# Three projections of a softmax layer issued whole instead of in two portions

## The chip, the cores and the metric

One Trainium2 chip, one kernel launch on all 8 of its cores. Each core works on its own: it holds one batch entry (1024 tokens of 256 features), computes everything that its own output needs, and writes 256 of the 1024 rows. The metric is the device time of the slowest core, in microseconds. The engines of a core are called by their names in the profile: PE (matrix multiply) with PEld (its weight loads), DVE (vector), ACT (scalar), POOL (GpSimd), SP (DMA issue).

## The reference

The input goes through six residual sublayers: a mixture of experts, a softmax attention, the same mixture again, a ternary feed-forward, an attention with squared scores, and the ternary feed-forward again. The change lies in the softmax attention. Cut to what matters:

```
q = rope(LN(x) @ wq.T + bq)           # 16 heads of 16
k = rope(LN(x) @ wk.T + bk)           # 4 heads of 16, each shared by 4 query heads
v = LN(x) @ wv.T + bv
scores = q . k * scale + tril(ones)   # the mask is added, so every key is seen
p = softmax(scores)
x = x + (p @ v) @ wo.T + bo
```

Because the mask only adds one, all 1024 keys count for every query, and each core computes the whole attention of its batch entry.

## The kernel before, in words

The tokens are worked in two halves of 512 columns. The normalized tokens, turned so that features lie on partitions, are in `XT` (f32, two feature halves of 128 by 1024 tokens). The rotation is folded into the weights `fold.WT` (f32). `Project.ORDER` lists six projections: for the first token half k, q of heads 0 to 7, q of heads 8 to 15, then the same three for the second half. Each is a matrix product over 256 features, so two f32 matmuls into one PSUM bank: d = 0 starts the sum, d = 1 ends it and signals `ready`. In the trace one such f32 matmul is two MATMUL records, so a portion is a group x2 and a whole projection a group x4. Then ACT writes the high f16 part with the bias (`high`, line 1314), DVE the rest (`low`, line 1319), and SP stores both to DRAM and reloads them into the stacked layouts `QS` and `KS` (`store`, `load`).

The first half's three projections run at the end of the layer before, as wholes (`project`, line 1326). The second half's three (numbers 3, 4, 5) run inside the softmax layer, in the stretch before its loop, by `part` (line 1334).

In that stretch PE goes through 44 slots (`AHEAD`): `maxima(a)`, one f16 matmul of 128 queries by 512 keys (line 1553), whose row maxima DVE takes with one reduction (line 1717). A slot needs one of the PSUM banks 6, 7 and 5, and waits until DVE has reduced the slot that used the bank before, so PE is at most three slots ahead of DVE. Between the slots, at fixed places by the slot number, PE does other work: two turns of the normalized tokens (after slots 3 and 4), projection 3 (after slot 7, its second portion after slot 9), `stack(3)` (after slot 12; it waits for the `low` of projection 3), projection 4 (after 15 and 17), projection 5 (after 20 and 22), and the values of four token tiles (after 25, 27, 29, 31). DVE goes through the same 44 slots in its own order and does `low` of projections 2 to 5 after slots 5, 11, 19 and 24. After slot 24 it also joins the maxima of the first head pair, which POOL splits (`parts`, from line 1756) and PE turns (line 1561).

Then the loop begins: 64 steps, each with two pairs of score matmuls (line 1575), two exponentials on ACT (line 1689), the product with the values (line 1590) and up to four further slots of maxima. All orders are written out by hand; each engine executes its own list strictly in order, and semaphores tie the lists together.

Of the kernel before, what the change touches and what calls it, by code (L numbers as in the profile page):

```python
# [1377 lines left out]
def softmax_attention(k, ctx, PS, C, L, KH, project, norm, QS, KS, VA, O, WQ, gate_up, squares, proj, X, XH, XL, out, dram, qk_parts, beside):  # L1378
# [146 lines left out]
    def tensor(pe):  # L1525
        def stack(j):
            kind, at, n = STACKS[j]
            dst = PS[:, STACK_BANKS[j], :]
            if j >= 2:
                pe.wait_ge(stacked, j - 1 if j == 2 else j)  # L1530
            if kind == "k":
                pe.wait_ge(part_low, part[n, KD] + 1)
                pe.matmul(dst, L["sel_k"][:, 0, at, :], KH[:, n, :], start=True, stop=False)
                pe.matmul(dst, L["sel_k"][0:KVD, 1, at, :], KL[:, n, :], start=False, stop=True).then_inc(stack_ready, 1)
            else:
                m, q = at // TPC, at % TPC
                pe.wait_ge(part_low, part[n, m] + 1)
                pe.matmul(dst, L["sel_q"][:, 0, q, :], QH[:, 2 * n + m, :], start=True, stop=False)
                pe.matmul(dst, L["sel_q"][:, 1, q, :], QL[:, 2 * n + m, :], start=False, stop=False)
                pe.matmul(dst, L["sel_t"][:, :], L["q_tiles"][:, n, :], start=False, stop=True).then_inc(stack_ready, 1)  # L1540

        def maxima(a):
            pe_, i, e, kh = slot_place(a)
            half, pair = pe_ // HPAIRS, pe_ % HPAIRS
            rows = slice(e * HALF, e * HALF + MROW)
            if (pe_, i, e, kh) in first_use:
                for stack_of, block in ((("q", pair, half), part[half, pair // TPC]), (("k", pair // 2, kh), part[kh, KD])):
                    if stack_of in STACKS:
                        pe.wait_ge(stacked, STACKS.index(stack_of) + 1)
                    else:  # L1550
                        pe.wait_ge(rows_loaded[block], LOADS)
            free(pe, ("max", a))
            pe.matmul(PS[:, bank["max", a], :], QS[rows, pair, half * CH + i * P:half * CH + (i + 1) * P],  # L1553
                      KS[rows, pair // 2, kh * CH:(kh + 1) * CH], start=True, stop=True).then_inc(a_ready, 1)
            if a in rows_after and a < NSLOTS - 1:
                turn_rows(rows_after[a])
# [40 lines left out]
        for a in range(AHEAD):  # L1597
            maxima(a)
            if a in (3, 4):
                if a == 3:  # L1600
                    pe.wait_ge(stacked, 2)
                norm.turn(pe, 1, a - 3)
            if a == 7:
                pe.wait_ge(norm.hi_ready, 2 * KD)
                pe.wait_ge(part_low, 1)
                project.part(pe, 3, 0)
            if a == 9:
                project.part(pe, 3, 1)
            if a == 12:
                stack(3)  # L1610
            if a == 15:
                pe.wait_ge(part_low, 2)
                project.part(pe, 4, 0)
            if a == 17:
                project.part(pe, 4, 1)
            if a == 20:
                pe.wait_ge(part_low, 3)
                project.part(pe, 5, 0)
            if a == 22:
                project.part(pe, 5, 1)  # L1620
            if 25 <= a < 33 and a % 2:
                t = TPC + (a - 25) // 2
                project.values(pe, t, t + 1)
# [182 lines left out]
    def sync(sp):  # L1806
# [56 lines left out]
        for p in range(2, NPAIRS):  # L1863
            max_rows(p)

    return Engines(tensor, scalar, vector, gpsimd, sync), Last(turn_o, normalize, norm_done, leveled)

# [1347 lines left out]
```

## Time and profile before

| | |
|---|---|
| runs before | 581.6, 636.04, 583.5 us; median 583.5 us |
| profiled execution, its own time | 581.94 us |
| its spans by core | 576.1 to 579.9 us (slowest: core 1) |
| busy on the page | PE 509.4, PEld 251.8, DVE 428.1, ACT 357.0, POOL 185.0 us |
| softmax layer's first DVE work on core 1 | 127.72 us |
| first exponential of the loop on core 1 | 168.81 us |

A row of a timeline gives start, duration, engine, line, operation, how many instructions were merged, and in brackets the idle time of that engine before it with what ended the wait.
### The profile page before, as it was taken

Reading aid. Unit: us, or ns where it says so; the run is one execution under the profiler, and the core shown is the slowest. Engines: PE = TensorE matmul, PEld = TensorE weight load, DVE = VectorE, ACT = ScalarE, POOL = GpSimd, SP = SyncE. Lnnn points to the kernel's source line nnn. Section 1 sums busy time; section 2 is a strip of 40 time slices with the busy share of each in tenths; the row PEclk is TensorE's granted clock in tenths of the full one; section 3 lists DMA queues with packets and bytes.
Section 4 is the critical chain, followed back from the end, with each engine's and each line's share of the span. In section 5 each row is a group of like instructions: output and inputs, shape, how many; then the busy total and the mean of one; then the engine's idle time right before and its main releaser. Section 6 shows DMA issues by size and latency. Waiting matters only on the chain. (4 is left out here: it accounts for less than half of the span.)

```text
span 579.6 us, 10279 instructions; the slowest of 8 cores (576.1 to 579.9 us)
## 1 busy us (share of the span) xinstructions
PE 509.4 (88%) x3814; PEld 251.8 (43%) x3814; DVE 428.1 (74%) x913; ACT 357.0 (62%) x528; POOL 185.0 (32%) x223
## 2 busy tenths in 40 slices
PE   0698999887989899999999997998988998999966
PEld 0444655542322223332323353644564554845544
DVE  3757789756898999999997637879876774673244
ACT  0637775533547787887887885673544876775724
POOL 1010100500017876676564510017603554100004
PEclk9879999996758999999999999999999999998979
DMA  8780000003320000000000000000005200000000
GB/s 217 227 260 5 0 1 2 0 16 90 103 74 2 1 1 2 1 2 2 1 3 3 1 1 1 1 1 1 1 1 129 108 2 0 1 1 2 3 0 18
DMA packets 16256, 18.63 MB, mean 32 GB/s; under 512 B 7960, under 2 KB 13752, under 8 KB 15952
## 3 DMA queue, kind: packets, MB, share of 16 engines
q1 hardware_dynamic: 14672, 17.26, 10.3%
q10 hardware_dynamic: 1536, 0.73, 0.5%
q8 instruction: 30, 0.49, 0.3%
q14 instruction: 18, 0.15, 0.1%
HBM read 16.34 MB, written 1.57 MB: 31 GB/s over the span
## 5 line engine op out<-in xcount | busy, mean ns | idle before, releaser
L1717 DVE TENSOR_REDUCE maxima<-banks 128x1 f32<-128x512 f32 x256 | 159.4, 682 | 13.4 <-PE banks L1553 11.9
L1689 ACT ACTIVATE pt<-banks 128x1024 f32<-128x1024 f32 x128 | 129.1, 1025 | 38.0 <-PE banks L1575 34.1
L1553 PE MATMUL banks<-k_stack,q_stack 48*128 48x512 f16 x256 | 88.0, 417 | 3.9 <-DVE maxima L1717 2.8
L1590 PE MATMUL banks<-pt,v_aug 128*32 128x256 f32 x1024 | 80.8, 396 | 0.1
L1575 PE MATMUL banks<-q_stack,k_stack 58*128 58x512 f16 x256 | 70.4, 396 | 0.0
L1553 PEld LDWEIGHTS banks<-k_stack,q_stack 48*128 48x128 f16 x256 | 21.1, 94 | 70.8 <-DVE maxima L1717 44.3
L1766 POOL TENSOR_TENSOR pt<-pt,own 128x512 f32<-128x512 f32 x32 | 40.7, 1279 | 20.6 <-ACT pt L1689 20.6
L660 PE MATMUL banks<-x_high,w 128*128 128x512 f16 x104 | 42.2, 406 | 3.6 <-DVE moe_s L756 3.6
L660 PE MATMUL banks<-x_low,w 128*128 128x512 f16 x104 | 42.0, 404 | 0.0
L2032 PE MATMUL banks<-x_high,w 128*128 128x512 f16 x104 | 39.4, 379 | 1.6 <-DVE w_gate_up L2124 1.6
L2032 PE MATMUL banks<-x_low,w 128*128 128x512 f16 x104 | 39.4, 379 | 0.0
L1590 PEld LDWEIGHTS banks<-pt,v_aug 128*32 128x32 f32 x1024 | 21.6, 109 | 39.1 <-issue 28.2
L963 PE MATMUL banks<-x_high,wq_ternary 128*128 128x512 f16 (+1 forms) x88 | 30.7, 358 | 2.6 <-DVE ff_h L1075 1.6
L1036 POOL TENSOR_TENSOR ff_ss<-ff_ss,ff_sq 128x512 f32<-128x512 f32 (+1 forms) x21 | 24.7, 1175 | 24.3 <-ACT ff_sq L1008 24.1
L963 PE MATMUL banks<-x_low,wq_ternary 128*128 128x512 f16 (+1 forms) x88 | 30.6, 358 | 0.0
L2092 ACT ACTIVATE w_gate_up<-banks 128x512 f32<-128x512 f32 x26 | 15.5, 596 | 24.4 <-PE banks L2032 24.2
L2052 PE MATMUL banks<-w,q_scale 128*128 128x256 bf16 x208 | 27.1, 273 | 3.7 <-DVE q_scale L2128 2.2
L756 DVE TENSOR_TENSOR moe_s<-banks,moe_s 128x512 f32<-128x512 f32 x26 | 17.8, 688 | 15.8 <-ACT moe_s L737 10.9
L1075 DVE SCALAR_TENSOR_TENSOR ff_h<-banks,ffn_scale,ff_s 128x512 f32<-128x512 f32 (+1 forms) x22 | 14.4, 653 | 20.1 <-PE banks L963 13.5
L682 PE MATMUL banks<-w,moe_h_halves 128*128 128x256 bf16 x208 | 27.1, 273 | 1.7 <-DVE moe_h_halves L760 1.5
L737 ACT ACTIVATE moe_s<-banks 128x512 f32<-128x512 f32 x26 | 15.2, 590 | 18.7 <-PE banks L660 18.7
L2124 DVE TENSOR_TENSOR w_gate_up<-banks,w_gate_up 128x512 f32<-128x512 f32 x26 | 17.9, 688 | 11.5 <-ACT w_gate_up L2092 7.8
(402 smaller groups left out, 1010.6 us busy)
## 6 DMA issues: line engine op xcount, KB each, us to landing
w<-in_w SPq DMA_DIRECT2D x3, 832.0 KB, 9.2
w_gate_up<-in_w_gate_up SPq DMA_DIRECT2D x1, 2048.0 KB, 10.8
v_aug<-in_zeros SPq DMA_DIRECT2D x4, 512.0 KB, 8.0
q_stack<-qk_parts SPq DMA_DIRECT2D x18, 64.0 KB, 2.2
w_proj<-in_w_proj SPq DMA_DIRECT2D x1, 1024.0 KB, 10.8
q_stack<-in_zeros SPq DMA_DIRECT2D x2, 512.0 KB, 6.5
k_stack<-qk_parts SPq DMA_DIRECT2D x12, 48.0 KB, 2.0
x<-in_x ACTq DMA_DIRECT2D x1, 512.0 KB, 7.6
```

The source lines that it names most:

```text
L660: mm = pe.matmul(PS[:, bank, :], w[:, d, cols], src[:, d, n * CH:(n + 1) * CH], start=(d == 0 and q == 0), stop=(d == 1 and q == 1))
L682: mm = pe.matmul(Y[:, j, :], HP[:, b, part, j * P:(j + 1) * P], W["w2"][:, c, :], start=(c == 0 and part == 0 and j % 2 == 0), stop=(c == ...
L963: mm = pe.matmul(PS[:, bank, 0:CH], GU[:, d, cols_at(off + c * P, P)], src[:, d, n * CH:(n + 1) * CH], start=(d == 0 and q == 0), stop=(d ...
L1036: pool.tensor_tensor(SS[:, n % 2, :], SS[:, n % 2, :], SQ[:, b, :], ALU.add).then_inc(ss_ready, 1)
L1553: pe.matmul(PS[:, bank["max", a], :], QS[rows, pair, half * CH + i * P:half * CH + (i + 1) * P], KS[rows, pair // 2, kh * CH:(kh + 1) * CH ...
L1575: pe.matmul(PS[:, 2 * j + e, :], KS[rows, unit, s * P:(s + 1) * P], QS[rows, 2 * unit + j, half * CH:(half + 1) * CH], start=True, stop=Tr ...
L1590: mm = pe.matmul(PO[32 * g:32 * g + 32, cols], VA[:, ev % NKV, key_tile(r), :], PT[:, r % PT_BUF, g, cols], start=(st == 0 and piece == 0) ...
L1689: act.activation(PT[:, r % PT_BUF, 2 * j:2 * j + 2, :], PS[:, 2 * j:2 * j + 2, :], ACT.Exp).then_inc(exp_done, 1)
L1717: dve.tensor_reduce(M[:, p, e * TPC + i:e * TPC + i + 1, kh], PS[:, bank["max", a], :], X_AX, ALU.max).then_inc(max_done, 1)
L1766: pool.tensor_tensor(tile, tile, L["own"][:, :].unsqueeze(1).broadcast_to([P, GRP, P]), ALU.mult).then_inc(own_masked, 1)
L2032: mm = pe.matmul(PS[:, bank, :], w[:, d, cols], src[:, d, n * CH:(n + 1) * CH], start=(d == 0 and q == 0), stop=(d == 1 and q == 1))
L2052: mm = pe.matmul(Y[:, j, :], HP[:, b, part, j * P:(j + 1) * P], W["w2"][:, c, :], start=(c == 0 and part == 0 and j % 2 == 0), stop=(c == ...
```

## The change

The three projections of the second half keep their first portion's place. The second portion moves from two slots later to right behind the first. Nothing is added or taken away: the same matmuls go to the same banks, and no wait is changed.

```
             if a == 7:
                 pe.wait_ge(norm.hi_ready, 2 * KD)
                 pe.wait_ge(part_low, 1)
                 project.part(pe, 3, 0)
-            if a == 9:
                 project.part(pe, 3, 1)
             if a == 12:
                 stack(3)
             if a == 15:
                 pe.wait_ge(part_low, 2)
                 project.part(pe, 4, 0)
-            if a == 17:
                 project.part(pe, 4, 1)
             if a == 20:
                 pe.wait_ge(part_low, 3)
                 project.part(pe, 5, 0)
-            if a == 22:
                 project.part(pe, 5, 1)
```

## Rows read from the trace of the kernel before

**Rows 1.** The page: busy time by engine, and the granted clock in 40 slices.
```profile
PE 509.4 (88%) x3814; PEld 251.8 (43%) x3814; DVE 428.1 (74%) x913; ACT 357.0 (62%) x528; POOL 185.0 (32%) x223
...
PEclk9879999996758999999999999999999999998979
```
**Rows 2.** Busy time by stretch, core 1: stretch, length, busy by engine, PEclk, DMA.
```profile
155.20:167.90 12.70, 10.32 (x33) 3.86 (x32) 12.00 (x27) 7.50 (x13) 1.37 (x6) 0.64 0.24 68
180.00:420.00 240.00, 225.74 (x1992) 93.02 (x1993) 205.46 (x435) 173.89 (x210) 126.39 (x143) 1.00 0.01 2
```
**Rows 3.** Timeline of PE, core 1, before the loop.
```profile
137.63 1.97 PE L1334 MATMUL banks<-x_turned,wqk_t 128*64 128x512 f32 x2
139.53 0.61 PE L1553 MATMUL banks<-k_stack,q_stack 48*128 48x512 f16 x2
...
145.28 2.08 PE L1334 MATMUL banks<-x_turned,wqk_t 128*128 128x512 f32 x2
147.28 0.61 PE L1553 MATMUL banks<-k_stack,q_stack 48*128 48x512 f16 x2
...
152.66 1.12 PE L1334 MATMUL banks<-x_turned,wqk_t 128*128 128x512 f32 x2
153.72 0.94 PE L1553 MATMUL banks<-k_stack,q_stack 48*128 48x512 f16 x3
```
**Rows 4.** Timeline of DVE, core 1, the same stretch.
```profile
140.18 1.29 DVE L1717 TENSOR_REDUCE maxima<-banks 128x1 f32<-128x512 f32 x2 [1.28 <-PE banks L1553]
...
143.43 0.73 DVE L1319 SCALAR_TENSOR_TENSOR k_low<-banks,bqk_t,k_high 64x512 f16<-64x512 f32 x1
...
145.08 1.89 DVE L1717 TENSOR_REDUCE maxima<-banks 128x1 f32<-128x512 f32 x3 [0.31 <-PE banks L1553]
147.92 1.29 DVE L1717 TENSOR_REDUCE maxima<-banks 128x1 f32<-128x512 f32 x2 [0.95 <-PE banks L1553]
...
151.68 0.74 DVE L1319 SCALAR_TENSOR_TENSOR x_low<-banks,bqk_t,x_high 128x512 f16<-128x512 f32 x1
152.34 3.09 DVE L1717 TENSOR_REDUCE maxima<-banks 128x1 f32<-128x512 f32 x5
```
**Rows 5.** PE and its weight loads, core 1, whole projections of the first half.
```profile
117.71 1.88 PE L1326 MATMUL banks<-x_turned,wqk_t 128*128 128x512 f32 x4
119.42 0.38 PE L670 MATMUL banks<-cwt,sel 128*128 128x512 bf16 x1
```
**Rows 6.** Granted clock by stretches of 2 us, core 1, columns as in rows 2.
```profile
138.00:140.00 2.00, 2.00 (x4) 0.10 (x2) 0.90 (x2) 0.00 (x0) 0.00 (x0) 0.50 0.30 88
140.00:142.00 2.00, 2.00 (x6) 0.40 (x5) 1.29 (x2) 0.09 (x1) 0.00 (x0) 0.61 0.35 97
146.00:148.00 2.00, 2.00 (x5) 0.29 (x4) 1.04 (x3) 0.00 (x0) 0.00 (x0) 0.50 0.47 128
152.00:154.00 2.00, 2.00 (x7) 0.50 (x6) 2.00 (x4) 0.18 (x1) 0.00 (x0) 1.00 0.61 183
176.00:178.00 2.00, 2.00 (x18) 0.53 (x12) 0.88 (x2) 0.69 (x1) 2.00 (x3) 0.50 0.01 2
```
**Rows 7.** First exponential of the loop, ACT timeline: core 1, core 4, core 5.
```profile
168.81 1.02 ACT L1689 ACTIVATE pt<-banks 128x1024 f32<-128x1024 f32 x1 [5.99 <-PE banks L1575]
167.00 1.02 ACT L1689 ACTIVATE pt<-banks 128x1024 f32<-128x1024 f32 x1 [7.09 <-PE banks L1575]
166.10 1.02 ACT L1689 ACTIVATE pt<-banks 128x1024 f32<-128x1024 f32 x1 [6.08 <-PE banks L1575]
```
**Rows 8.** First DVE work of the layer, DVE timeline: core 1, core 4, core 5.
```profile
127.72 0.17 DVE L446 TENSOR_TENSOR ln_softmax_w<-token_stats 128x4 f32<-128x4 f32 x1 [1.35 <-PEq L94]
124.66 0.17 DVE L446 TENSOR_TENSOR ln_softmax_w<-token_stats 128x4 f32<-128x4 f32 x1 [1.35 <-PEq L94]
126.62 0.17 DVE L446 TENSOR_TENSOR ln_softmax_w<-token_stats 128x4 f32<-128x4 f32 x1 [1.35 <-PEq L94]
```
**Rows 9.** Timeline of PE, core 4: the first portion of projection 5.
```profile
148.18 1.12 PE L1334 MATMUL banks<-x_turned,wqk_t 128*128 128x512 f32 x2
```

More of the change, by code:

```diff
@@ L1606, in tensor @@
                 project.part(pe, 3, 0)
-            if a == 9:
                 project.part(pe, 3, 1)
@@ L1613, in tensor @@
                 project.part(pe, 4, 0)
-            if a == 17:
                 project.part(pe, 4, 1)
@@ L1618, in tensor @@
                 project.part(pe, 5, 0)
-            if a == 22:
                 project.part(pe, 5, 1)
```

## The prediction

> **What bounds the kernel now.** I read the page first. PE is busy 88% of the span and DVE 74% [rows 1], but these are averages over stages. The granted clock has one deep dip, in slices 10 to 13 of 40, from 130 to 188 us, and the change lies in its first part. I then read busy time by stretch. From 155.2 to 167.9 us, between the last projection and the loop, DVE is busy 12.00 of 12.70 us; in the loop PE takes over with 225.74 of 240 us, at full clock [rows 2]. So what reaches the loop's start late is late to the end: behind it stands a long stage that is bound by PE and has no slack to give back.
>
> Last I read the timelines of PE and DVE side by side [rows 3, 4]. DVE reduces slots at one per 0.60 us where nothing holds it (five from 152.34 us are 3.09 us with the overlap of the last). It idles for PE 1.28 us before slot 8, 0.31 before slot 13 and 0.95 before slot 16 [rows 4]. PE is the slow one there because the clock is at 0.50, 1.2 GHz, from 138 to 140 and 146 to 148 us, and at 1.00 from 152 to 154 us [rows 6]. At 1.2 GHz a portion of projection 3 takes 139.53 - 137.63 = 1.90 us and one of projection 4 takes 147.28 - 145.28 = 2.00 us; at 2.4 GHz one of projection 5 takes 153.72 - 152.66 = 1.06 us [rows 3]. PE can be three slots ahead, which is 3 x 0.60 = 1.8 us of DVE's work. A portion is just covered by that or not quite; a whole projection at 1.2 GHz is not covered.
>
> **The change, part by part.** All three edits are the same move, and no DMA, no wait and no other queue's instruction is in it. A whole takes less than two portions. Each portion behind an f16 slot shows its first weight load: a whole of the first half at 2.4 GHz, its load out of sight, took 119.42 - 117.71 = 1.71 us [rows 5], so a portion alone would be 0.85 us at 2.4 GHz and 1.71 us at 1.2 GHz. So a portion of projection 3 exposes 1.90 - 1.71 = 0.19 us, one of projection 4 0.29 us, one of projection 5 1.06 - 0.85 = 0.21 us, and the whole exposes that once. I take wholes of 3.61, 3.71 and 1.92 us. The Trainium skill, page "TensorE: Matmul & The Clock Gate", section "Step-by-step: what each phase is for", says that PE pulls a weight load ahead of matmuls in flight. By that rule a portion would show no load, a whole would be just two portions as they stand, and the sum below would be larger by up to 0.7 us; a portion behind a slot does show the load in the rows, so the trace disagrees at that place.
>
> *Projection 3.* The whole runs from 137.63 to 141.24 us. Slot 8 follows; DVE gets it 0.65 us later, as it did before (139.53 to 140.18 us), so at 141.89 us. Before, DVE had reduced slots 8 and 9 under the second portion. Now slots 8 to 11 come in a row, 4 x 0.60 us, and `low` of projection 3, which is queued behind slot 11 on DVE, starts at 144.29 us and not at 143.43 us [rows 4]: **+0.86 us**. That ACT has the high part earlier is worth nothing, since this `low` waits for its place in DVE's queue. PE waits in `stack(3)` for it, with slots 13 and on queued behind; all of that starts 0.86 us later.
>
> *Projection 4.* Its start moves from 145.28 to 146.14 us, it ends at 149.85 us, and DVE gets slot 16 at 150.49 us, having finished slot 15 at about 147.7 us: an idle time of 2.8 us in one piece. Slots 16 to 19 are 2.4 us, so `low` of projection 4 starts at 152.9 us and not at 151.68 us [rows 4]. The delay is now 1.2 us, **+0.35 us** for this projection. The two slots that used to hide under its second portion are lost (1.2 us), but DVE had idled behind them anyway.
>
> *Projection 5.* PE may issue slot 20 once slot 17 is reduced, at 151.7 us, and starts the whole at about 152.2 us. With the clock at 1.00 there, as before [rows 6], it ends at 154.1 us, and slot 21 reaches DVE at about 154.5 us. DVE is through `low` at 153.55 us and slot 20 at 154.15 us: **+0.35 us** idle, where the row from 152.34 us has none. If the clock is at 0.50 there, the whole takes 3.71 us and DVE idles 2.4 us: this is the upper bound. The lower bound of all three is a gain of 0.7 us, the three exposed loads, if the slots ahead covered DVE each time.
>
> *What follows.* The sum is 0.86 + 0.35 + 0.35 = 1.56 us, at slot 24. From there to the loop DVE has work without pause but for waits on the same PE and POOL steps, which all come later by as much. SP stores and reloads projection 3 behind its `low`, 0.9 us later too, but what it loads is first needed by slot 34, at least 14 x 0.60 us behind the row from 152.34 us [rows 4] and so 17 us behind that `low`; the later stores and reloads in SP's queue move with their own `low`. ACT idles 5.99 us before its first exponential [rows 7], so it gives no cover and is no bound. I take the whole 1.5 us to the end. For the profiled execution this is 581.94 + 1.5 = 583.4 us. The runs shown are 581.6 and 583.5 us beside one of 636.04 us, their median is 1.6 us above the profiled one, and the middle of the two close ones is 582.5 us; with 1.5 us I say **584.0 us**.
>
> **The rivals.**
>
> *A, the clock rises sooner, and it ends faster.* The place is the whole of projection 4. Before and at the rise between 140 and 142 us PE was busy 2.00 of 2.00 us [rows 6]; a whole is 3.7 us of unbroken work. If the clock is at 1.00 from the beginning of projection 4, it takes 1.92 and not 3.71 us, and DVE gets slot 16 2.0 us earlier than in my forecast: 582.0 us. If projection 3 gets it too, its `low` is not late but 1.0 us early, and the time is 580.0 us. The Trainium skill, same page, section "HAM oscillation — how this bites in real kernels", advises to do a contraction's pieces in a row so that PE stays at full clock, which is this rival. Against it: the total of PE's work does not grow, the split portions leave PE full too (2.00 of 2.00 us from 146 to 148 us, at 0.50) [rows 6], and the new pause while PE waits for DVE at slots 19 and 20 is a reason for a lower clock. It decides from where the clock rises before 147 us. For it also speaks the spread of cores: from the layer's first DVE work to the first exponential, core 5 needs 166.10 - 126.62 = 39.48 us, core 1 168.81 - 127.72 = 41.09 us, core 4 167.00 - 124.66 = 42.34 us [rows 7, 8]. The same program thus varies by 2.9 us, and I find nothing but the clock's steps that differs. Chance 0.16.
>
> *B, projection 5 falls into the low clock, slower.* After projection 4 PE now waits for DVE for about 1 us. If the clock doesn't rise, the third term is 2.4 us and not 0.35 us: +3.6 us, 586.1 us. It decides from where PEclk is still 0.50 at the start of projection 5. Against it: on five of eight cores (2 to 6) both portions of projection 5 stand with 1.12 us, as the first on core 4 [rows 9], so the rise came well before them. Chance 0.16.
>
> *C, the delay is given back.* The loop's first steps run at 0.50 on every core, until about 178 us on core 1 [rows 6]. If the rise there comes at the same moment whatever the work, or a core before the loop is held by something that does not move, nothing is left: 582.5 us. I find no wait on a DMA or on ACT that could do it. Chance 0.15.
>
> *D, over 2%.* This would need 11.7 us. The one thing of that size is the low clock lasting far into the loop, where PE has 225.74 of 240 us [rows 2]. Nothing in the change reaches there. Chance 0.01; as much for a gain of that size.
>
> **How the numbers follow.** Forecast 0.51, A 0.16, B 0.16, C 0.15, and 0.02 beyond. The forecast's own range is 582.8 to 585.2 us (the sum from 0.9 to 2.2 us over 582 to 583 us). With B's 586.1 us, half of A and the 1.9 us between the close runs the range is 580.8 to 587.0 us. About 2% is what a measurement of this kernel tells from no change, and all named cases lie within 0.7% of before. So faster 0.01, same 0.97, slower 0.02.
>
> **What would show it.** Line 1334 stands as three groups x4 of about 3.6, 3.7 and 1.9 us, and its busy time falls. DVE has an idle time of about 3.0 us before slot 8, 2.8 us before slot 16, and 0 to 0.4 us before slot 21. `low` of projection 3 starts 0.9 us later, counted from the layer's first DVE work. From that to the first exponential core 1 needs 42.6 us and not 41.09 us, and the eight cores move by 1.5 us on average. The loop and all behind it keep their length. I am wrong if a whole at 1.2 GHz takes clearly more or less than 3.7 us, if the granted clock between 137 and 155 us changes its pattern on most cores, or if the loop itself gets longer or shorter by more than 1 us.

## The result, and the profile after

The changed kernel takes 586.15 us (median of 7 runs, 585.35 to 616.31), the kernel before 583.5 us. The ratio of the two is **1.0073**, with a 95% interval from 1.0046 to 1.0100: slower by 0.7%, about 4.3 us, well inside 2% and clear of no change. The profiled execution took 585.42 us, 3.5 us over the one before. (Both kernels have executions in which a die is disturbed; ratios and core statistics here leave them out.)

The page of the changed kernel gives the busy time by engine and the granted clock in 40 slices.

```profile
span 583.6 us, 10261 instructions; the slowest of 8 cores (579.0 to 583.6 us)
...
PE 511.4 (88%) x3796; PEld 252.1 (43%) x3814; DVE 427.9 (73%) x913; ACT 356.8 (61%) x528; POOL 184.9 (32%) x223
...
PEclk9879999996557999999999999999999999999979
```

Busy times are those of [rows 1] within 2 us, so nothing was added (18 of PE's matmul records are missing on this core: x3796 beside x3814 weight loads). The clock's dip is two tenths deeper in its second slice and one in its fourth. The spans of the cores, with their mean clock:

```profile
core 0: 580.2 us, clock 0.954
core 1: 583.1 us, clock 0.940
core 2: 583.1 us, clock 0.946
core 3: 579.9 us, clock 0.954
core 4: 583.6 us, clock 0.940
core 5: 579.2 us, clock 0.954
core 6: 579.0 us, clock 0.954
core 7: 583.1 us, clock 0.945
```

There are two kinds of core: about 579 to 580 us, and 583 us. Before, all lay between 576.1 and 579.9 us. Timeline of PE in the changed kernel, core 1, which answers to [rows 3]:

```profile
136.81 3.67 PE L1334 MATMUL banks<-x_turned,wqk_t 128*64 128x512 f32 x4
140.42 0.69 PE L1553 MATMUL banks<-k_stack,q_stack 48*128 48x512 f16 x3
141.68 0.39 PE L1553 MATMUL banks<-k_stack,q_stack 48*128 48x512 f16 x1 [0.57 <-DVE maxima L1714]
142.28 0.39 PE L1553 MATMUL banks<-k_stack,q_stack 48*128 48x512 f16 x1 [0.21 <-DVE maxima L1714]
144.21 0.59 PE L1533 MATMUL banks<-k_high,sel_k 74*128 74x512 f16 x1 [1.55 <-DVE k_low L1319]
...
145.69 3.78 PE L1334 MATMUL banks<-x_turned,wqk_t 128*128 128x512 f32 x4
149.41 1.03 PE L1553 MATMUL banks<-k_stack,q_stack 48*128 48x512 f16 x3
150.80 1.20 PE L1553 MATMUL banks<-k_stack,q_stack 48*128 48x512 f16 x2 [0.36 <-DVE maxima L1714]
151.93 3.78 PE L1334 MATMUL banks<-x_turned,wqk_t 128*128 128x512 f32 x4
155.64 1.03 PE L1553 MATMUL banks<-k_stack,q_stack 48*128 48x512 f16 x3
```

Each projection is one group x4. The distances between starts are 3.61, 3.72 and 3.71 us: the sizes forecast for 1.2 GHz, also for the third, which was forecast at 2.4 GHz. Between slot 10 and `stack(3)` PE pauses three times, for 0.57 + 0.21 + 1.55 = 2.33 us; then `stack(3)` (line 1533) runs at 1.2 GHz, its first matmul 0.59 us long. In the kernel before, the same core paused once there, for 1.91 us, and the same matmul took 0.38 us, at 2.4 GHz:

```profile
144.31 0.38 PE L1533 MATMUL banks<-k_high,sel_k 74*128 74x512 f16 x1 [1.91 <-DVE k_low L1319]
```

It was at 0.38 us on six of the eight cores before (not on 4 and 6), and is at 0.58 or 0.59 us on all eight now. DVE of the changed kernel, core 1, which answers to [rows 4]:

```profile
140.93 2.48 DVE L1714 TENSOR_REDUCE maxima<-banks 128x1 f32<-128x512 f32 x4 [2.85 <-PE banks L1553]
143.33 0.73 DVE L1319 SCALAR_TENSOR_TENSOR k_low<-banks,bqk_t,k_high 64x512 f16<-64x512 f32 x1
...
145.41 1.89 DVE L1714 TENSOR_REDUCE maxima<-banks 128x1 f32<-128x512 f32 x3 [0.74 <-PE banks L1553]
150.05 2.48 DVE L1714 TENSOR_REDUCE maxima<-banks 128x1 f32<-128x512 f32 x4 [2.75 <-PE banks L1553]
152.45 0.74 DVE L1319 SCALAR_TENSOR_TENSOR x_low<-banks,bqk_t,x_high 128x512 f16<-128x512 f32 x1
...
156.28 2.48 DVE L1714 TENSOR_REDUCE maxima<-banks 128x1 f32<-128x512 f32 x4 [2.49 <-PE banks L1553]
```

DVE waits 2.85, 2.75 and 2.49 us, once for each whole, and 0.74 us behind `stack(3)`, where it waited 0.31 us before [rows 4]. Core 3, a fast core, has the third at 2.4 GHz and waits 0.26 us for it:

```profile
151.94 1.98 PE L1334 MATMUL banks<-x_turned,wqk_t 128*128 128x512 f32 x4
```

```profile
154.28 2.48 DVE L1714 TENSOR_REDUCE maxima<-banks 128x1 f32<-128x512 f32 x4 [0.26 <-PE banks L1553]
```

The granted clock on core 1, columns as in [rows 2] (PEclk is the third from the right):

```profile
142.00:144.00 2.00, 0.45 (x2) 0.09 (x1) 2.00 (x5) 0.00 (x0) 0.00 (x0) 1.00 0.00 0
144.00:146.00 2.00, 1.79 (x6) 0.54 (x7) 1.25 (x3) 0.60 (x1) 0.00 (x0) 0.51 0.20 50
...
148.00:150.00 2.00, 2.00 (x5) 0.13 (x3) 0.00 (x0) 0.49 (x1) 0.00 (x0) 0.50 0.41 119
...
152.00:154.00 2.00, 2.00 (x3) 0.97 (x4) 1.79 (x3) 0.00 (x0) 0.00 (x0) 0.50 0.31 88
154.00:156.00 2.00, 2.00 (x4) 0.26 (x4) 0.00 (x0) 0.26 (x1) 0.00 (x0) 0.50 0.37 131
...
180.00:420.00 240.00, 225.72 (x1992) 91.05 (x1985) 204.97 (x434) 171.84 (x205) 125.29 (x141) 0.99 0.01 2
```

In [rows 6] the clock is at 1.00 from 152 to 154 us; here it is at 0.50. From 142 to 144 us it is still at 1.00, and it has fallen when `stack(3)` begins at 144.21 us. The stretch from 180 to 420 us holds the same work as in [rows 2].

From here on times are counted on each core from the layer's first DVE work (line 446), since that moment itself varies by 4 us between cores. The table has the means of all eight cores in each kernel's profiled execution, read from the timelines of DVE and ACT: the start of `low` of projections 3, 4 and 5, the first exponential, and the length of the loop to its last exponential. The ratio is to the kernel before.

| kernel | low 3 | low 4 | low 5 | first exp. | loop | ratio, 95% interval |
|---|---|---|---|---|---|---|
| before | 15.81 | 23.81 | 27.53 | 41.20 | 169.9 | 1 |
| after | 16.40 | 25.30 | 30.22 | 44.16 | 170.5 | 1.0073, 1.0046 to 1.0100 |
| only3 | 16.23 | 24.91 | 28.86 | 42.72 | 170.1 | 1.0046, 1.0025 to 1.0066 |
| only4 | 15.83 | 24.18 | 27.90 | 41.30 | 170.2 | 1.0000, 0.9983 to 1.0017 |
| only5 | 15.70 | 23.32 | 27.19 | 41.19 | 169.9 | 1.0015, 1.0000 to 1.0030 |
| m34 | 16.39 | 25.21 | 29.77 | 43.60 | 170.5 | 1.0077, 1.0060 to 1.0095 |
| low_early | 14.66 | 25.02 | 30.41 | 44.30 | 169.6 | 1.0039, 1.0026 to 1.0053 |
| low_early_before | 15.19 | 23.82 | 27.72 | 41.50 | 171.0 | 1.0045, 1.0028 to 1.0061 |
| fill_after | 16.07 | 23.07 | 27.21 | 40.97 | 169.7 | 1.0015, 1.0003 to 1.0026 |
| fill12_after | 16.53 | 24.81 | 29.17 | 43.00 | 171.0 | 1.0059, 1.0041 to 1.0077 |
| fill_no12_after | 16.26 | 25.24 | 29.42 | 43.41 | 170.0 | 1.0034, 1.0013 to 1.0055 |
| fill_whole | 14.96 | 23.08 | 27.23 | 41.15 | 170.1 | 1.0031, 1.0013 to 1.0048 |
| fill_before | 14.99 | 20.99 | 24.71 | 38.44 | 170.9 | 0.9954, 0.9938 to 0.9971 |
| fill_more | 13.85 | 19.84 | 23.57 | 40.69 | 169.5 | 0.9991, 0.9974 to 1.0008 |
| fill_best | 13.41 | 19.41 | 23.13 | 37.03 | 171.7 | 0.9951, 0.9922 to 0.9981 |

The first exponential is 2.96 us later in the mean, and the mean span 3.0 us longer (578.4 to 581.4 us). The loop is 0.7 us longer as well, which comes back below; what lies ahead of the layer (0.7 us longer in the mean) and behind the loop (1.3 us shorter) holds nothing of the change. The loss before the loop arises in steps of 0.59 us up to low 3, 0.90 us up to low 4, 1.20 us up to low 5 and 0.27 us behind. The third step is really two: on five cores low 5 follows low 4 by 4.1 us, on three (1, 4 and 7) by 6.3 us, against 3.7 us before.

### The profile page after: what moved, and what is told of

It reads as the page before. It is cut to its first block and busy times, and to the rows that moved or that the text cites. A ratio compares the mean times of both kernels' runs of the same rounds, so it can differ in the third digit from the quotient of the medians.

```text
span 583.6 us, 10261 instructions; the slowest of 8 cores (579.0 to 583.6 us)
## 1 busy us (share of the span) xinstructions
PE 511.4 (88%) x3796; PEld 252.1 (43%) x3814; DVE 427.9 (73%) x913; ACT 356.8 (61%) x528; POOL 184.9 (32%) x223
## 5 line engine op out<-in xcount | busy, mean ns | idle before, releaser
L1553 PE MATMUL banks<-k_stack,q_stack 48*128 48x512 f16 x256 | 90.2, 428 | 5.0 <-DVE maxima L1714 4.2
L737 ACT ACTIVATE moe_s<-banks 128x512 f32<-128x512 f32 x26 | 15.2, 590 | 18.5 <-PE banks L660 18.5
```

## The experiments

**One projection at a time.** Each kernel is the one before with one or two of the three moves.

`only3`, `only4`, `only5`: one of these alone; `m34`: the first two.

```
-            if a == 9:
                 project.part(pe, 3, 1)
...
-            if a == 17:
                 project.part(pe, 4, 1)
...
-            if a == 22:
                 project.part(pe, 5, 1)
```

> Projection 3 whole, 4 and 5 in portions as before. Theory 1 (DVE's cover): the delay comes from the two slots that no longer hide under the second portion; it is a fixed term for each projection, so low of projection 3 starts 0.6 to 0.9 us later after the layer's first DVE work (before 15.8 us, mean of the cores), and the first exponential 0.9 us later (before 41.2 us, mean): ratio 1.001. Theory 2 (the clock): the pieces alone cost little, but each pause of PE before projection 4 and 5 leaves them at 1.2 GHz; here projection 5 is in portions, so no core shows the long idle of DVE of 2.5 us before slot 21, and the first exponential moves by 0.5 us or less.

> Projection 4 whole, 3 and 5 in portions. Theory 1: low of projection 4 starts 0.35 us later, the first exponential too (41.5 us). Theory 2: the second half of the whole is done at 1.2 GHz on more cores, and the pause behind it leaves projection 5's first portion at 1.2 GHz on some cores: the first exponential is 1 us later in the mean, and the stretch between low of 4 and low of 5 stays 3.7 us, since portions are covered by the slots ahead.

> Projection 5 whole, 3 and 4 in portions. Theory 1: 0.35 us later on every core. Theory 2: without a longer pause of PE before it, the clock has risen as before on five cores and comes during it on three, so the idle of DVE before slot 21 is 0 to 0.4 us on most cores, 1.5 us on the others; no core shows the 2.5 us of after. Mean of the first exponential 41.7 us.

> Projections 3 and 4 whole, 5 in portions. Theory 1: 0.86 + 0.35 = 1.2 us later, low of projection 5 at 28.7 us after the layer's first DVE work, on every core alike. Theory 2: projection 5 in the low clock costs the slots ahead nothing when it stands in portions (they cover 1.8 us), so the three slowest cores of after lose their 2.5 us and the spans of the cores lie within 2 us; mean of the first exponential 43 us. Both: the ratio is 1.003 and clearly under that of after, which is 1.0073.

Projection 3 alone costs 0.46%, far over the 0.1% expected; projection 4 alone costs nothing that can be measured, projection 5 alone 0.15%, its interval reaching down to nothing; 3 and 4 together cost as much as all three. By the ratio the three moves sum to 0.61%, which the intervals can't tell from the 0.73% of all three. By the first exponential, in one execution of each, they don't add up: 1.52, 0.10 and -0.01 us alone, 2.96 us together.

Moving projection 3 is enough to put `stack(3)` and all of projection 4 under the low clock: from `low` 3 to the start of projection 4 all eight cores of `only3` need 2.36 or 2.37 us, as in the changed kernel (before: 1.72 to 2.36 us, 2.0 us in the mean), and both portions of projection 4 take 2.07 or 2.08 us on all eight. On core 4 of `only3` projections 4 and 5, both in portions and untouched, run at 1.2 GHz throughout (groups x2 of 2.07 and 2.08 us); that core's first exponential is at 44.87 us where the others have 42.2 to 42.7 us. In `m34` three cores (0, 3 and 4) have both portions of projection 5 so. Theory 2 expected portions to be covered at 1.2 GHz, and theory 1 the same delay on every core. Neither is so. DVE on core 0 of `m34`:

```profile
153.41 0.74 DVE L1319 SCALAR_TENSOR_TENSOR x_low<-banks,bqk_t,x_high 128x512 f16<-128x512 f32 x1
154.07 0.68 DVE L1715 TENSOR_REDUCE maxima<-banks 128x1 f32<-128x512 f32 x1
155.54 1.29 DVE L1715 TENSOR_REDUCE maxima<-banks 128x1 f32<-128x512 f32 x2 [0.79 <-PE banks L1553]
158.09 1.29 DVE L1715 TENSOR_REDUCE maxima<-banks 128x1 f32<-128x512 f32 x2 [1.26 <-PE banks L1553]
...
159.37 0.74 DVE L1319 SCALAR_TENSOR_TENSOR x_low<-banks,bqk_t,x_high 128x512 f16<-128x512 f32 x1
```

The two waits are 0.79 + 1.26 = 2.05 us, and low 5 follows low 4 by 5.96 us. The whole on core 1 of the changed kernel has 6.31 us there. So of the 2.6 us over 3.7 us that the slow cores lose at projection 5, 0.35 us are the whole's and 2.2 us the clock's.

**The place in DVE's queue.** In the changed kernel, `low` of projection 3 goes up past three slots (`low_early`); in the kernel before, past one (`low_early_before`).

```
-            if a == 11:
+            if a == 8:
                 project.low(dve, 3)
```

(in `low_early_before`: `a == 10`)

> The changed kernel (all three whole), but on DVE the low part of projection 3 is done after slot 8 and not after slot 11. Theory 1 (the queue place): the whole's cost for projection 3 comes from this low part, queued behind four slots that arrive in a row. Moved up, it starts at 14.7 us after the layer's first DVE work (after: 16.4), the pause of PE before stack(3), 1.55 us, falls to 0.3 us or less, projection 4 starts at 17.1 us (after: 18.7, before: 17.5 to 18.5) and the first exponential is at 41.2 to 42.5 us in the mean (after 44.2). Ratio to before 1.000 to 1.003. Theory 2 (the clock gate alone, whatever the order): the long pieces at 1.2 GHz cost the same, and the first exponential stays above 43.5 us.

> The kernel before, but the low part of projection 3 after slot 10 and not slot 11. It starts 0.6 us earlier (15.2 us after the layer's first DVE work, mean of cores, and not 15.8), and stack(3) and projection 4 with it. Theory 1: the first exponential is 0.6 us earlier, 40.6 us. Theory A adds that a shorter pause before stack(3) makes the clock rise earlier on some cores: up to 1 us earlier, 40.2 us. Ratio 0.998 to 0.999.

`low_early` does start this `low` at 14.66 us, 1.7 us earlier, and the pause of 1.55 us right before `stack(3)` is gone. But projection 4 starts at 18.4 us in the mean and not at 17.1 us, only 0.4 us earlier than in the changed kernel, and the first exponential stays at 44.30 us, as theory 2 had it. Core 1, DVE and then PE at slot 12, shows why:

```profile
141.00 0.69 DVE L1714 TENSOR_REDUCE maxima<-banks 128x1 f32<-128x512 f32 x1 [2.99 <-PE banks L1553]
141.61 0.73 DVE L1319 SCALAR_TENSOR_TENSOR k_low<-banks,bqk_t,k_high 64x512 f16<-64x512 f32 x1
142.27 4.26 DVE L1714 TENSOR_REDUCE maxima<-banks 128x1 f32<-128x512 f32 x7
```

```profile
143.00 0.39 PE L1553 MATMUL banks<-k_stack,q_stack 48*128 48x512 f16 x1 [0.86 <-DVE maxima L1714]
```

DVE now works without a gap from 141.00 to 146.5 us, and PE waits for it. The wait behind the whole, 2.99 us, is the loss; the order of what follows can't repair it, as PE may run only three slots ahead. The term of 0.86 us was thus put down to the wrong cause, the place in the queue. The ratio, 1.0039, is nevertheless under that of the changed kernel. Over all executions the mean core is the same (581.0 us in both) and the slowest core 1.2 us shorter (582.9 for 584.1 us), so what is smaller is the spread of the cores.

The expectation for `low_early_before` fell as well: slower by 0.45% where 0.1 to 0.2% faster was expected. One core (1) has projection 5's portions at 2.07 and 1.77 us, and two (5 and 6) have loops of 174.4 and 174.5 us where the others have 169.6 to 170.0 us. The clock makes these loops long: on all cores PE waits for POOL inside the loop, 1.90 us on core 5 and 1.88 us on core 0, ending at about 197 us, and behind that pause the clock falls a second time on cores 5 and 6. Cores 5 and 0, columns as above:

```profile
195.00:200.00 5.00, 3.10 (x25) 0.88 (x21) 3.18 (x7) 2.87 (x4) 4.64 (x7) 0.71 0.00 1
200.00:206.00 6.00, 6.00 (x40) 1.71 (x36) 3.31 (x8) 1.72 (x3) 1.27 (x1) 0.50 0.01 3
```

```profile
200.00:206.00 6.00, 6.00 (x64) 1.93 (x56) 5.96 (x12) 4.75 (x5) 2.11 (x2) 1.00 0.01 3
```

No core of the kernel before has this second fall. In the changed kernel five have a part of it, which is where its loop is longer: cores 0, 1, 4 and 7 with loops of 170.6 or 170.7 us, and core 2 with 172.3 us, where the other three have 169.8 us. Why it meets some cores and not others the rows don't show. A shift of 0.6 us in one small instruction moved the time by 2.6 us, through the clock.

**Work in PE's pauses.** If PE's pauses keep the clock low, useless matmuls in them must bring it up, though they add work and remove no wait. The function `fill` is the same in all kernels, called behind the slots named. It writes 512 columns of a bank that is free there (3, later 4), and no value depends on it.

```
+        def fill(n, bank, cols=CH):
+            for _ in range(n):
+                pe.matmul(PS[:, bank, 0:cols], L["identh"][:, :], QH[:, 0, 0:cols], start=True, stop=True)
...
+            if a in FILL:
+                if a >= 15 and not filled:
+                    pe.wait_ge(stacked, 4)
+                    filled.append(a)
+                fill(FILL[a], 3 if a < 15 else 4, FCOLS)
```

The four kernels with a useless matmul behind slot 15 or later (`fill_after`, `fill_no12_after`, `fill_whole`, `fill_more`) thus have a wait on `stacked` that the others lack. It holds nothing up: in their timelines no useless matmul before the loop stands behind an idle time of PE.

`fill_after`: the changed kernel with `{10: 1, 12: 3, 18: 1, 19: 1}`. `fill12_after`: `{12: 3}`. `fill_no12_after`: `{10: 1, 18: 1, 19: 1}`.

> The changed kernel with six useless f16 matmuls of 128x512 in PE's pauses: one behind slot 10, three behind slot 12 (ahead of stack(3)), one each behind slots 18 and 19. No value depends on them. They add no dependency; low of projection 3 stays where it is. Theory A (the pauses keep the clock down): the rise comes before or within projection 4, no core has projection 5 at 1.2 GHz (no group x4 of 3.78 us at its place), and the first exponential comes at 42 us in the mean instead of 44.2: ratio 1.001. Theory B (only DVE's lost cover and the queue place count): the same as after or up to 0.5 us worse, 44.2 to 44.7 us, with three cores again over 45.5 us.

> The changed kernel with the three useless matmuls behind slot 12 alone, in the pause ahead of stack(3), 1.55 us in after. If this pause alone decides the clock of projections 4 and 5, the result is that of fill_after: projection 4 at 1.98 us on most cores, first exponential at 41.0 us in the mean. If the pauses behind slots 10, 18 and 19 count as much, projection 4 is at 1.98 us on some cores only and the first exponential comes at 42 to 43 us. Under the theory of DVE's cover alone: 44 us.

> The changed kernel with useless matmuls behind slots 10, 18 and 19 alone, none in the pause ahead of stack(3). With fill12_after (slot 12 alone: 43.0 us, ratio 1.0059) and fill_after (all: 41.0 us, 1.0015) it completes the four cases. If the one behind slot 10, just behind the whole of projection 3, is what keeps the engine's work unbroken until the clock rises, projection 4 is at 1.98 us on most cores and the first exponential at 41 to 42 us. If only the two pauses together decide, it stays at 43 to 44 us, ratio 1.006. In both cases those behind 18 and 19 keep projection 5 off 3.78 us on all cores.

`fill_after` behaves as theory A said. Six of eight cores have projection 4 at 1.98 us, none has 3.78 us at projection 5, and the first exponential comes at 40.97 us. Six added matmuls take 0.6% off the changed kernel (1.0073 to 1.0015). Three of them shorten the pause before `stack(3)` from 1.55 to 0.80 us. PE of core 0:

```profile
141.76 0.82 PE L1599 MATMUL banks<-x_high,identh 128*128 128x512 f16 x3
143.38 0.38 PE L1535 MATMUL banks<-k_high,sel_k 74*128 74x512 f16 x1 [0.80 <-DVE k_low L1319]
...
144.22 1.98 PE L1334 MATMUL banks<-x_turned,wqk_t 128*128 128x512 f32 x4
```

The clock there, in the same columns as above, on core 0:

```profile
144.00:146.00 2.00, 2.00 (x8) 0.68 (x4) 1.86 (x3) 0.60 (x1) 0.00 (x0) 1.00 0.38 96
```

and on core 1, the one core on which projection 4 still took 3.78 us:

```profile
144.00:146.00 2.00, 2.00 (x6) 0.72 (x3) 1.52 (x3) 0.60 (x1) 0.00 (x0) 0.50 0.38 100
```

The fill behind slot 12 alone did that on one core only, ratio 1.0059, and one core (0) was again at 3.78 us for projection 5. Slots 10, 18 and 19 alone brought projection 5 to 1.98 us on all eight cores but left projection 4 at 3.78 us on seven: the fills behind 18 and 19, between projections 4 and 5, guard projection 5. In the kernels that have them, 13 cores had projection 4 at 3.78 us and none of these had projection 5 there; without them it was three of six in the changed kernel. For projection 4 neither the fill behind slot 10 nor that behind slot 12 is enough. Whether both together are, or all four, these three kernels don't tell apart; nor could I see in the rows why cores with equal work differ. That stays open.

`fill_before`: the kernel before with `{1: 1, 3: 1, 4: 1, 6: 1, 12: 3}`. `fill_whole`: the changed kernel with the same and `{18: 1, 19: 1}`. `fill_more`: the kernel before with `{1: 2, 2: 1, 3: 2, 4: 2, 6: 2, 12: 4, 26: 3}` and one behind each of 33 to 43. `fill_best`: as `fill_more`, without 26 and 33 to 43.

> The kernel before with seven such matmuls in PE's pauses: one each behind slots 1, 3, 4 and 6, three behind slot 12. Theory A (the pauses lower the clock): the clock falls later than 131 us or rises before 140 us, the portions of projection 3 take 1.1 us and not 1.97, and the first exponential comes 2 us earlier than 41.2 us: ratio 0.996. Theory B: no change, or 0.3 us later where a useless matmul delays a slot.

> The changed kernel with the useless matmuls of fill_before (slots 1, 3, 4, 6 one each, 12 three) and one each behind slots 18 and 19. If the clock is at 2.4 GHz from projection 3 or 4 on as in fill_before, what is left between the two is the cost of a whole against portions at 2.4 GHz: 1.9 us against the 1.8 us of three slots ahead. Theory A: 0.3 to 0.5 us for each of projections 4 and 5, 0.4 to 0.9 us for projection 3, so the first exponential comes 1 to 1.8 us later than in fill_before (38.4 us), at 39.4 to 40.2 us; ratio to the kernel before 0.998. Theory B (the cost of the whole is DVE's cover whatever the clock): 3 us later than fill_before, 41.4 us.

> The kernel before with more useless matmuls: two behind slots 1, 3, 4 and 6, one behind 2, four behind 12, three behind 26, and one behind each of 33 to 43. Theory A: more cores keep 2.4 GHz from the layer's start as core 5 did in fill_before (first exponential 36.1 us), and the loop's first steps no longer run at 1.2 GHz: the loop is 1.5 to 3 us shorter than 170.9 us; ratio 0.990 to 0.994. Against it: where the clock stays at 1.2 GHz, a useless matmul of 0.43 us and a slot of 0.6 us with its load come close to DVE's pace, and the slots 33 to 43 take up to 2 us longer: ratio 0.997.

> The kernel before with the early useless matmuls of fill_more alone (two behind slots 1, 3, 4 and 6, one behind 2, four behind 12), none behind slots 26 and 33 to 43. If theory A holds and the late ones were the whole loss of fill_more, low of projection 5 starts 23.6 us after the layer's first DVE work in the mean, as there (fill_before 24.7, before 27.5), and the first exponential at 37.3 us and not 40.7 us: ratio 0.993, 0.2% under fill_before's 0.9954. If early useless matmuls at 1.2 GHz delay slots on the cores where the clock has fallen, the ratio is that of fill_before or up to 0.998.

`fill_before` is faster than the kernel before, by 0.46%: projections 4 and 5 are at 1.12 or 1.13 us a portion on all cores, and on cores 5 and 6 projection 3 is high too (1.07 us). The first portion of projection 4 on core 1, 2.08 us before [rows 3]:

```profile
144.09 1.13 PE L1334 MATMUL banks<-x_turned,wqk_t 128*128 128x512 f32 x2
```

`fill_whole` gives the price of a whole at 2.4 GHz, where both kernels have cores in the same state up to low 3. Its core 0 has low 3, 4 and 5 at 16.10, 22.56 and 26.68 us, core 1 of `fill_before` at 16.15, 22.15 and 25.88 us. The distances are 6.46 against 6.00 us and 4.12 against 3.73 us: a whole costs 0.46 and 0.39 us (with the two fills behind slots 18 and 19 in it; the five cores of the changed kernel with projection 5 at 1.98 us give 4.08 against 3.72 us, 0.36 us, without them). The ratio, 1.0031, missed the 0.998 expected. The means differ by 2.7 us, more than the 1 to 1.8 us expected, because five cores of `fill_whole` still have projection 4 at 3.78 us and none of `fill_before`. On three of them (1, 3 and 4) the clock had been high during projection 3 and fell in the pause behind it.

`fill_more` has the earlier clock, low 5 at 23.57 us, but then loses it: on six cores the useless matmuls behind slots 33 to 43 run at 1.2 GHz and set the pace, 18.5 or 18.6 us from low 5 to the first exponential where the two others have 12.9 us. The ratio is 0.9991 where 0.990 to 0.994 was expected. On core 0 (L1555 are slots, L1599 useless matmuls):

```profile
162.71 0.61 PE L1555 MATMUL banks<-k_stack,q_stack 48*128 48x512 f16 x1
163.25 0.61 PE L1599 MATMUL banks<-x_high,identh 128*128 128x512 f16 x1
163.79 0.61 PE L1555 MATMUL banks<-k_stack,q_stack 48*128 48x512 f16 x1
```

A slot takes 163.79 - 162.71 = 1.08 us there instead of DVE's 0.60 us. Without these, `fill_best` has the first exponential at 37.03 us, as worked out (37.3 us), 4.2 us before the kernel before. It has the lowest median, 578.08 us, and the ratio 0.9951 (0.993 expected); `fill_before` can't be told from it. The clock at the start of its stretch, core 0:

```profile
128.00:134.00 6.00, 5.73 (x27) 2.01 (x27) 3.20 (x5) 4.61 (x9) 1.84 (x4) 1.00 0.59 111
134.00:140.00 6.00, 4.99 (x19) 1.20 (x17) 5.92 (x10) 1.00 (x2) 0.00 (x0) 1.00 0.28 77
```

The profiled execution itself, 582.26 us, was hardly faster than the kernel before. Three of its cores (2, 6 and 7) lose the gain in a loop of 174.4 us, with the second fall of the clock told of above (from 194 to 202 us the clock is at 0.50 on core 2 and at 1.00 on core 0). Of eleven executions four took 580.8 to 583.0 us and seven 575.5 to 578.2 us. The mean core is 4.2 us shorter than before, the time by the ratio 2.9 us. The slowest core decides.

## Why the prediction was wrong

The time, 586.15 us, lies inside the range (580.8 to 587.0 us), and "within 2%" held. But the forecast was 1.5 us and the loss 4.3 us, almost three times as much; that it lies in the range is owed to rival B, which came to pass on three cores and had a chance of 0.16.

- **The size of a whole** was right: 3.61, 3.72 and 3.71 us at 1.2 GHz against 3.61 and 3.71 us, 1.98 us shown at 2.4 GHz. The busy time of line 1334, which was to fall, rose on core 1 from 10.66 to 11.23 us, as more of it ran at 1.2 GHz. The rule that the prediction cites beside these sizes has a condition in that section of the Trainium skill: the load is pulled ahead when the row groups don't conflict, or when it goes to the background weight buffer. In the rows the visible loads stand where a 128-row load follows 48-row slots; whether that condition was met there, no run here tells, so the prediction's "the trace disagrees" says too much.
- **Projection 3, +0.86 us**: 0.59 us in the mean, 0.71 us on core 1. The idle time before slot 8 was 2.85 us for 3.0 us. The cause named, `low` behind four slots in DVE's queue, was wrong (`low_early`); the cause is the wait itself, since the slots behind it come later with or without this `low`.
- **Projection 4, +0.35 us**: 0.90 us in the mean, and 0.87 us on core 1. Two things are in it. From `low` 3 to the start of projection 4 core 1 needs 2.36 us for 1.85 us before, since `stack(3)` and the slots behind it now run at 1.2 GHz; the prediction had this stretch move without growing, a clock term that it put at nothing (0.5 us on core 1, 0.36 us in the mean). From there to `low` 4 core 1 needs 6.76 us for 6.40 us, the 0.35 us forecast, but the mean is 0.5 us, as I took core 1's clock of before, where projection 4 was at 1.2 GHz anyway, for that of all cores. Cores 2, 3 and 5 had one of its portions partly or wholly at 2.4 GHz (groups of 1.61, 1.43 and 1.12 us for 2.08); in the changed kernel six of eight did the whole in 3.78 us.
- **Projection 5, +0.35 us, "with the clock at 1.00 there, as before"**: this is the step that failed, and the one that sets the slowest core. On five cores it held to the digit (4.1 - 3.7 us). On cores 1, 4 and 7 rival B happened, and cost 2.6 us where I had put 2.4 us. I had its place, its price and its sign; what I had wrong was its chance, 0.16. I held against it that five cores of before had projection 5 at 1.12 us a portion, and passed over the other three (0, 1 and 7), whose first portion took 1.55 to 1.62 us: there the clock rose only within it. One such core is enough, as the time is that of the slowest of eight. Over all executions 14 of 40 cores of the changed kernel have a span over 583 us, and none of 608 of the kernel before. With 14 in 40 a core, and cores independent of each other, the chance that at least one of eight has it is 1 - 0.65^8 = 0.97; each of the five executions had one to four. The mean core is 2.7 us longer (578.3 to 581.0 us), the slowest 3.7 us (580.5 to 584.1 us); the last microsecond is this spread. Core 2 reached 583.1 us another way, by a loop of 172.3 us.
- **What follows**: as forecast, nothing before or in the loop gave the delay back, and rival C did not come. But the loop did not keep its length: it is 0.7 us longer in the mean, 2.2 us on core 2, by the second fall of the clock. That the clock's pattern could change in the loop was in no term of the sum.
- **Rival A** and the advice of the Trainium skill, page "TensorE: Matmul & The Clock Gate", section "HAM oscillation — how this bites in real kernels", to run a contraction's pieces in a row so that the clock stays up: here the opposite was measured, and the measurement decides. The piece in a row is longer, but behind it PE must wait for DVE (2.33 us of pauses before `stack(3)` on core 1 for 1.91 us), and `stack(3)` ran at 1.2 GHz on eight cores instead of two. What that section rests on, that pauses bring the clock down, is what `fill_after` and `fill_before` bear out: with less pause, projection 4 is at 1.98 us on six of eight cores and at 1.12 or 1.13 us a portion on all.

A further failure is in my own experiments' expectations: I thought portions were covered at 1.2 GHz. `m34` shows that they lose 2.05 us there; the portions of projection 5 before were cheap because the clock had risen.

## What to carry to other kernels

Where an engine's clock depends on how steadily it works, price a reordering in both clock states and ask which pauses it makes longer; the state was worth 2.2 us here and the order itself 0.4 us a piece. With independent cores and the slowest setting the time, a mishap's chance on one core must be raised to at least one of eight. And try useless work in the pauses of a throttled engine before anything cleverer, but only where the engine has room for it at its low clock too.

## What had not been expected of the hardware

Useless matmuls made the kernel faster: seven of them for 0.46%, thirteen, in `fill_best`, for 0.49%, which is not measurably more. On the changed kernel six of them took the first exponential from 44.16 to 40.97 us. And the same program enters its loop with a spread of 2.9 us from core to core (39.48 to 42.36 us before), goes on with loops of 169.4 to 174.4 us in `fill_best`, where the clock falls again behind a pause of PE inside the loop, and changes these by where a 0.7 us instruction of another engine stands (`low_early_before`).
